# Layer 0 attention: the row maximum of unmasked score chunks by a ScalarE copy and a VectorE scan

## Chip, cores and metric

One core of one Trainium2 chip. The metric is the device time of one execution in microseconds (us), on the slowest core; here there is one. Engines are named as in the profile: PE (TensorE), DVE (VectorE), ACT (ScalarE), POOL (GpSimd), SP (SyncE).

## What is computed

Two transformer layers over x of shape 4 x 1024 x 128. Layer 0 is layer norm, causal attention with 16 heads of 8 channels, and a top-2 mixture of eight experts; layer 1 is another attention and another mixture. Only the attention of layer 0 is touched:

```
q = (x @ Wq).reshape(b, t, h, d) * d ** (-0.25)      # b 4, t 1024, h 16, d 8
k = (x @ Wk).reshape(b, t, h, d) * d ** (-0.25)
dot = einsum('bqhd,bkhd->bhqk', q, k), -inf where k is after q
out = einsum('bhqk,bkhd->bqhd', softmax(dot), v) @ Wo
```

Softmax needs, for each query row and head, a shift: the maximum over the keys that the row may see.

## The kernel before

Attention runs over 16 units, one for each batch and group of four heads (two row halves p of PE's array times two values of a). Each unit has two passes.

The first pass finds the row maxima. A unit is cut into 48 chunks (`CHUNKS`, L865 to L875): 128 queries of one head (block `qb`, 0 to 7) against up to 512 keys (`kt`, 0 or 1), `w` keys wide. Wide chunks (512) alternate with narrow ones (128, 256, 384). For each chunk PE runs one matmul into one of three PSUM banks (`first_pass`, L1004 to L1012; banks 0, 1 and 7 in turn, which the class `Uses` counts), and DVE takes the maximum along the keys (`reduce`, L1159 to L1169). Chunks that the diagonal crosses (32 of 48; eight of each width) go through `tensor_tensor_reduce` at L1166, which adds a strip with -1e30 above the diagonal and keeps the maximum; `dve` writes the sum to `masked`, where nothing reads it. The other 16 (query blocks 4 to 7 against the first 512 keys) have no mask and go through `tensor_reduce` at L1169. The maxima of `kt` = 1 lie in `late_maxima`; `make_shift` (L1182) merges them at L1187 and splits the negated maximum into three bf16 parts, which PE transposes (`turn_shift`) and SP writes as three more rows of `qs`, so that the second pass's matmuls subtract the maximum themselves.

The second pass of a unit has 12 steps (`STEPS`: query tile `qt`, key block `kb`). In each, PE computes transposed scores for two pairs of heads (`scores`, L1029; mask matmuls at L1044 and L1048 on the diagonal), ACT takes the exponential of each pair (L1139, 1024 wide at most), and PE multiplies with the values (`values`, L1052, L1064) one step later.

The order on every engine is written out by hand. While PE works on the second pass of one unit, it runs the first pass of later ones between its pieces: steps 0 to 5 carry the second 24 chunks of the next unit, steps 6 to 11 the first 24 of the unit after that (`cuts`, in five parts a step: after the first scores, after the second, twice behind a piece of the values, and at the end). DVE follows in the same order, with the output's division (`take_output`) after steps 1 and 5, the shift after step 5 and its copy after step 7. ACT has only the exponentials and a copy of the output (L1129) twice a unit. 72 chunks run before the first unit, with nothing beside them.

The semaphores around the change: PE's chunk waits for `bank_free` (L1009), which DVE raises once per chunk, in order, so that a chunk's matmul needs the chunk three uses earlier to be done; DVE waits for `max_ready`, which PE raises with the matmul (L1163); a score matmul waits for the exponential of two pairs earlier (`exp_done`, L1033); ACT waits for `score_ready`.

## Time and profile before

| | us |
|---|---|
| median of 3 runs | 1149.78 |
| lowest, highest | 1144.98, 1152.77 |
| the profiled execution | 1153.36 |
| its span | 1151.7 |

The span is what the profiler saw from the first to the last instruction; mean granted clock of PE 0.942 of its 2.4 GHz. Busy time of an engine is the union of its instructions; matmuls overlap each other, so a row's count times its mean is more than its busy time. A releaser is what ended an engine's idle time. Where several widths share a line, they are kept apart in the rows below.

### The profile page before, as it was taken

The page shows a single profiled execution, that of the slowest core. Times are in us where ns is not written, and L with a number is a line of the kernel's source. Part 1 is how long each engine was busy: PE and PEld are TensorE (multiplying, and loading weights), DVE is VectorE, ACT ScalarE, POOL GpSimd, SP SyncE. Part 2 cuts the span into 40 slices and gives each one's busy share as a digit, 9 for nine tenths or more (in the row PEclk, how much of TensorE's full clock was granted, in tenths as well). Part 3 has the DMA queues.
Part 4 walks back from the last instruction along what each step waited for, and adds up shares of the span by engine and source line. Part 5 has one row for each costly group of instructions (what it writes and reads, how often), then busy time and mean ns, then how long its engine had stood idle before and what let it go on. Part 6 is the DMA issues. An engine that isn't in the chain of part 4 may idle for free. (4 is left out here: it accounts for less than half of the span.)

```text
span 1151.7 us, 25794 instructions
## 1 busy us (share of the span) xinstructions
PE 1009.5 (88%) x8789; PEld 672.7 (58%) x8789; DVE 787.1 (68%) x2367; ACT 708.1 (61%) x1262; POOL 331.2 (29%) x458
## 2 busy tenths in 40 slices
PE   5968999999999999999869999958788887999974
PEld 3761333333333333333359999955566667999953
DVE  4759889888888887888138888748654333333356
ACT  4620466666666655666768888738734447777553
POOL 2031277500000000000003555530047721666620
PEclk9985799999999987999889999988989998999997
DMA  5531623231113111300416666341143343444252
GB/s 140 138 101 56 211 93 92 80 103 41 37 37 103 41 37 33 95 19 2 133 58 202 194 196 203 107 112 48 38 121 96 101 107 122 151 145 156 75 148 74
DMA packets 130390, 116.46 MB, mean 101 GB/s; under 512 B 26643, under 2 KB 115068, under 8 KB 130266
## 3 DMA queue, kind: packets, MB, share of 16 engines
q1 hardware_dynamic: 117466, 85.11, 26.5%
q0 software_dynamic: 11680, 29.36, 7.6%
q8 instruction: 70, 1.15, 0.4%
q10 hardware_dynamic: 1120, 0.40, 0.2%
q14 instruction: 54, 0.44, 0.1%
HBM read 74.35 MB, written 39.55 MB: 99 GB/s over the span
## 5 line engine op out<-in xcount | busy, mean ns | idle before, releaser
L1139 ACT ACTIVATE probs<-ps 128x1024 f32<-128x1024 f32 (+3 forms) x384 | 290.8, 813 | 196.8 <-PE ps L1048 137.1
L1166 DVE CUSTOM_DVE_ANT_0 masked<-ps,strip_q 128x384 bf16<-128x384 f32 (+3 forms) x512 | 233.2, 485 | 28.6 <-PE ps L1011 24.5
L1011 PE MATMUL ps<-ks,qs 48*128 48x512 bf16 (+3 forms) x768 | 230.6, 350 | 18.0 <-DVE maxima L1166 6.5
L1271 POOL DMA_INDIRECT y_rows<-y,places x156 | 155.6, 998 | 138.0 <-DVE y L1303 93.7
L1169 DVE TENSOR_REDUCE maxima<-ps 128x1 f32<-128x512 f32 x256 | 176.2, 688 | 25.8 <-PE ps L1011 23.0
L1064 PE MATMUL ps<-probs,vs 128*32 128x256 f32 (+3 forms) x2048 | 182.5, 432 | 0.3 <-ACT o_sb L1129 0.3
L1011 PEld LDWEIGHTS ps<-ks,qs 48*128 48x128 bf16 x768 | 63.8, 94 | 189.6 <-DVE maxima L1166 52.1
L1038 PE MATMUL ps<-qs,ks 51*128 51x512 bf16 (+3 forms) x768 | 155.5, 338 | 9.2 <-ACT probs L1139 7.4
L718 POOL DMA_INDIRECT x_slots<-XN,slot_of x128 | 125.1, 977 | 59.2 <-issue 37.7
L828 POOL COPY vs<-V 128x256 f32<-128x256 f32 x16 | 6.3, 405 | 249.5 <-PE ps L1064 249.4
L2119 ACT ACTIVATE hid<-ps,vec 128x256 f32<-128x256 f32 x156 | 59.1, 485 | 28.5 <-PE ps L1255 28.4
L2083 PE MATMUL ps<-ATT,hid 128*128 x624 | 73.0, 275 | 1.0 <-DVE y L1303 1.0
L1048 PE MATMUL ps<-half_mask_k,half_ident 64*128 64x128 bf16 x512 | 73.9, 217 | 0.0
L2083 PEld LDWEIGHTS ps<-ATT,hid 128*128 128x128 f32 x624 | 71.3, 192 | 1.2 <-issue 1.2
L1064 PEld LDWEIGHTS ps<-probs,vs 128*32 128x32 f32 x2048 | 41.8, 109 | 51.6 <-issue 41.8
L1044 PE MATMUL ps<-half_mask_k,half_ident 64*128 64x64 bf16 x512 | 69.4, 193 | 0.0
L1038 PEld LDWEIGHTS ps<-qs,ks 51*128 51x128 bf16 x768 | 44.9, 94 | 35.6 <-ACT probs L1139 22.5
L1255 PE MATMUL ps<-xt_parts,u_parts 128*128 128x256 f32 x468 | 62.9, 292 | 0.0
L1255 PE MATMUL ps<-z_parts,wg_parts 128*128 128x256 f32 x468 | 60.9, 286 | 1.7 <-issue 1.7
L2148 DVE TENSOR_TENSOR xt_parts<-xt,xt_parts 128x512 fp32r<-128x512 f32 (+1 forms) x20 | 13.6, 678 | 70.8 <-ACT xt_parts L2112 70.7
L1255 PE MATMUL ps<-xt_parts,w_parts 128*128 128x256 f32 x468 | 61.7, 289 | 0.0
L1255 PEld LDWEIGHTS ps<-xt_parts,w_parts 128*128 128x128 f32 x468 | 59.6, 198 | 0.2 <-DVE z L1518 0.2
(263 smaller groups left out, 1769.9 us busy)
## 6 DMA issues: line engine op xcount, KB each, us to landing
x_slots<-blank POOLq DMA_DIRECT2D x6, 1872.0 KB, 12.7
w<-in_L_ffn_w_dram SPq DMA_DIRECT2D x86, 128.0 KB, 2.8
wg<-in_L_ffn_wg_dram SPq DMA_DIRECT2D x39, 256.0 KB
picked<-in_L_ffn_w_dram SPq DMA_DIRECT2D x39, 256.0 KB
picked<-y_rows SPq DMA_DIRECT2D x32, 256.0 KB, 5.4
xs<-x_slots SPq DMA_DIRECT2D x19, 288.0 KB, 2.9
picked<-x_slots SPq DMA_DIRECT2D x19, 288.0 KB
qk_parts<-probs SPq DMA_DIRECT2D x36, 128.0 KB, 2.4
```

Of the source, the lines that this page charges most:

```text
L718: pool.indirect_dma_start(x_slots[layer], bass.IndirectOffsetOnAxis(ap=slot_of[:, k, n:n + 1], axis=0), XN[:, n, :], None, bounds_check=NG ...
L1011: pe.matmul(ps[:, bank, 0:w], qs[g][rows, a, qb * P:(qb + 1) * P], ks[g][rows, a, kt * TILE:kt * TILE + w], start=True, stop=True).then_in ...
L1038: m = pe.matmul(banks[p][:, 0:TILE - skip], ks[g][rows, pair, kb * P:(kb + 1) * P], qs[g][rows, pair, qt * TILE + skip:(qt + 1) * TILE], s ...
L1044: pe.matmul(banks[p][:, 0:HALF], half_ident[half, HALF:3 * HALF], half_mask_k[half, HALF:P], start=False, stop=False)
L1048: m = pe.matmul(banks[p][:, 0:P], half_ident[half, 0:P], half_mask_k[half], start=False, stop=True)
L1064: m = pe.matmul(ps[32 * h:32 * (h + 1), 6, lo:hi], vs[g][:, kb, 32 * h:32 * (h + 1)], probs[:, s % 2, 2 * (h % 2) + h // 2, lo - skip:hi - ...
L1139: act.activation(probs[:, s % 2, 2 * pair:2 * pair + 2, 0:w], ps[:, 2 + 2 * (k % 2):4 + 2 * (k % 2), 0:w], ACT.Exp)\
L1166: dve.tensor_tensor_reduce(masked[:, BANKS.index(bank), 0:w], ps[:, bank, 0:w], strip_q[:, TILE - w:], 1.0, NEG, ALU.add, ALU.max, accum_o ...
L1169: dve.tensor_reduce(dst, ps[:, bank, 0:w], AX.X, ALU.max).then_inc(bank_free, 1)
L1255: m = pe.matmul(out, a[:, i], b[:, j], start=start and n == 0, stop=stop and n == 2)
L1271: pool.indirect_dma_start(y_rows[layer], bass.IndirectOffsetOnAxis(ap=places[:, s % PLACES, j:j + 1], axis=0), y[:, s % 2, j, :], None, bo ...
L2083: m = pe.matmul(ps[:, 6, j * P:(j + 1) * P], hid[:, s % 2, f, j * P:(j + 1) * P], u2[:, bass.ds(expert[s, j // 2], 1), f, :].squeeze(1), s ...
```

## The change

For the 16 unmasked chunks of a unit, ACT copies keys 256 to 511 of the bank to SBUF (`half_row`, two buffers). DVE then runs one `tensor_tensor_scan` over 256 positions: at each, the running value becomes the maximum of itself, the lower half's value (from PSUM) and the upper half's (from `half_row`). The running values are written to `run`; each scan lies one column further left than the last, so that its last column, the chunk's maximum, stays. The masked chunk with `kt` = 1 of the same rows takes that column as the starting value of its own maximum, so `late_maxima` and the merge at L1187 are gone. The strip becomes bf16, and `masked` has two buffers in place of three, chosen by the number of the use. ACT takes its copies (`halves`) in the order of the chunks: those of a step's first two parts after its first exponential, those of the other three after its second. DVE has three new kinds of wait: for the use before the last (every chunk), for the copy (unmasked), and for the scan whose column it reads (masked, `kt` = 1).

```diff
-        strip_q = sb("strip_q", [P, TILE], F32)
+        strip_q = sb("strip_q", [P, TILE], BF16)
...
-            late_maxima = sb("late_maxima", [P, 2, 2, 2, BLK // 2], F32, c)
+            run = sb("run", [P, TILE // 2 + BLK], F32, c)
+            half_row = sb("half_row", [P, 2, TILE // 2], F32, c)
+            half_out = sem("half_out", c)
...
-            masked = sb("masked", [P, 3, TILE], BF16, c)
+            masked = sb("masked", [P, 2, TILE], BF16, c)
...
+            def is_uncovered(i):
+                p, a, qb, kt, w = CHUNKS[i]
+                return qb * P // TILE != kt
+
+            def uncovered_upto(i):
+                return sum(is_uncovered(j) for j in range(i))
+
+            UNCOVERED = uncovered_upto(NC)
...
+                def halves(uses, b, g, lo, hi):
+
+                    for i in range(lo, hi):
+                        n, bank = uses.take()
+                        if is_uncovered(i):
+                            act.wait_ge(max_ready, b * (GROUPS * NC) + g * NC + i + 1)
+                            act.activation(half_row[:, uncovered_upto(i) % 2, :], ps[:, bank, TILE // 2:TILE], ACT.Copy)\
+                                .then_inc(half_out, 1)
...
                             act.activation(probs[:, s % 2, 2 * pair:2 * pair + 2, 0:w],
                                            ps[:, 2 + 2 * (k % 2):4 + 2 * (k % 2), 0:w], ACT.Exp)\
                                 .then_inc(exp_done, 1)
+                            if more:
+                                first, end = (edges[0], edges[2]) if pair == 0 else (edges[2], edges[PARTS])
+                                halves(uses, bn, gn, off + first, off + end)
...
                 act.sem_inc(exp_done, 2)
                 act.sem_inc(o_out, 1)
+                uses = Uses(1)
+                halves(uses, 0, 0, 0, NC)
+                uses.take()
+                halves(uses, 0, 1, 0, HALFC)
...
+                run_uses = {}
+
+                def run_of(p, qb):
+
+                    at = BLK - 1 - 2 * (qb - BLK // 2) - p
+                    return run[:, at:at + TILE // 2]
+
                 def reduce(uses, b, g, lo, hi):
                     for i in range(lo, hi):
                         p, a, qb, kt, w = CHUNKS[i]
-                        bank = uses.take()[1]
-                        dve.wait_ge(max_ready, b * (GROUPS * NC) + g * NC + i + 1)
-                        dst = maxima[:, g % 2, p, a, qb:qb + 1] if kt == 0 else late_maxima[:, g % 2, p, a, qb - 4:qb - 3]
+                        n, bank = uses.take()
+                        dst = maxima[:, g % 2, p, a, qb:qb + 1]
                         if qb * P // TILE == kt:
-                            dve.tensor_tensor_reduce(masked[:, BANKS.index(bank), 0:w], ps[:, bank, 0:w], strip_q[:, TILE - w:], 1.0, NEG,
+                            dve.wait_ge(max_ready, b * (GROUPS * NC) + g * NC + i + 1)
+                            dve.wait_ge(bank_free, n - 1 + len(BANKS))
+                            earlier = NEG
+                            if kt > 0:
+                                dve.wait_ge(bank_free, run_uses[p, qb] + len(BANKS) + 1)
+                                earlier = run_of(p, qb)[:, TILE // 2 - 1:TILE // 2]
+                            dve.tensor_tensor_reduce(masked[:, n % 2, 0:w], ps[:, bank, 0:w], strip_q[:, TILE - w:], 1.0, earlier,
                                                      ALU.add, ALU.max, accum_out=dst).then_inc(bank_free, 1)
                         else:
-                            dve.tensor_reduce(dst, ps[:, bank, 0:w], AX.X, ALU.max).then_inc(bank_free, 1)
+                            run_uses[p, qb] = n
+                            dve.wait_ge(bank_free, n - 1 + len(BANKS))
+                            dve.wait_ge(half_out, (b * GROUPS + g) * UNCOVERED + uncovered_upto(i) + 1)
+                            dve.tensor_tensor_scan(run_of(p, qb), ps[:, bank, 0:TILE // 2], half_row[:, uncovered_upto(i) % 2, :],
+                                                   NEG, ALU.max, ALU.max).then_inc(bank_free, 1)
...
-                    cnt.mark(dve.tensor_tensor(late, late, late_maxima[:, g % 2].rearrange("x p a q -> x (p a) q"),
-                                               ALU.max))
-                    cnt.settle()
```

## Rows read from the trace of the kernel before

**Rows 1.** The page: span and part 1, busy time by engine

```profile
span 1151.7 us, 25794 instructions
...
PE 1009.5 (88%) x8789; PEld 672.7 (58%) x8789; DVE 787.1 (68%) x2367; ACT 708.1 (61%) x1262; POOL 331.2 (29%) x458
```

**Rows 2.** Windows: us, busy time of each engine (instructions), granted clock, DMA share, GB/s

```profile
86.40:121.90 35.50, 31.14 (x78) 7.67 (x80) 34.58 (x123) 0.00 (x0) 7.54 (x7) 0.54 0.31 92
...
298.10:312.40 14.30, 12.85 (x136) 5.26 (x128) 12.54 (x45) 9.82 (x16) 0.40 (x1) 1.00 0.27 70
...
298.10:326.90 28.80, 26.99 (x305) 11.04 (x297) 25.88 (x93) 18.94 (x28) 0.40 (x1) 1.00 0.14 37
...
423.00:443.00 20.00, 19.57 (x118) 5.90 (x122) 13.10 (x45) 8.00 (x9) 0.00 (x0) 0.51 0.06 12
```

**Rows 3.** Waits, 144 to 400 us: total us, times, longest

```profile
PEld ps L1011 <- DVE maxima L1166: 25.8, 52, 1.0
PEld ps L1011 <- DVE late_maxima L1166: 24.3, 45, 0.8
...
PEld ps L1011 <- DVE maxima L1169: 17.8, 44, 0.8
DVE maxima L1169 <- PE ps L1011: 12.4, 36, 0.5
```

**Rows 4.** Groups by form, DVE, 86 to 550 us

```profile
L1169 DVE TENSOR_REDUCE maxima<-ps 128x1 f32<-128x512 f32 x256 | 176.2, 688 | 25.8 <-PE ps L1011 23.0
L1166 DVE CUSTOM_DVE_ANT_0 masked<-ps,strip_q 128x512 bf16<-128x512 f32 x128 | 87.8, 686 | 6.6 <-PE ps L1011 6.6
L1166 DVE CUSTOM_DVE_ANT_0 masked<-ps,strip_q 128x384 bf16<-128x384 f32 x128 | 70.6, 552 | 8.3 <-PE ps L1011 6.4
L1166 DVE CUSTOM_DVE_ANT_0 masked<-ps,strip_q 128x256 bf16<-128x256 f32 x128 | 53.5, 418 | 12.2 <-PE ps L1011 10.4
L1166 DVE CUSTOM_DVE_ANT_0 masked<-ps,strip_q 128x128 bf16<-128x128 f32 x128 | 36.4, 284 | 1.5 <-PE ps L1011 1.1
...
L1187 DVE TENSOR_TENSOR maxima<-maxima,late_maxima 128x16 f32<-128x16 f32 x15 | 2.6, 175 | 0.5
```

**Rows 5.** Timeline, second half of a unit: start us, us, engine, line

```profile
314.30 0.29 DVE L1166 CUSTOM_DVE_ANT_0 masked<-ps,strip_q 128x128 bf16<-128x128 f32 x1
...
314.51 0.69 DVE L1169 TENSOR_REDUCE maxima<-ps 128x1 f32<-128x512 f32 x1
314.54 1.94 ACT L1139 ACTIVATE probs<-ps 128x1024 f32<-128x1024 f32 x2 [1.13 <-PE ps L1038]
...
314.68 0.38 PE L1011 MATMUL ps<-ks,qs 48*128 48x512 bf16 x1
...
315.45 0.69 DVE L1169 TENSOR_REDUCE maxima<-ps 128x1 f32<-128x512 f32 x1
...
320.62 1.51 ACT L1139 ACTIVATE probs<-ps 128x768 f32<-128x768 f32 x2 [1.09 <-PE ps L1048]
...
321.04 0.68 DVE L1169 TENSOR_REDUCE maxima<-ps 128x1 f32<-128x512 f32 x1
...
322.64 0.69 DVE L1169 TENSOR_REDUCE maxima<-ps 128x1 f32<-128x512 f32 x1 [0.46 <-PE ps L1011]
```

**Rows 6.** Groups by form, ACT, 86 to 590 us

```profile
L1139 ACT ACTIVATE probs<-ps 128x256 f32<-128x256 f32 x64 | 21.2, 381 | 16.0 <-PE ps L1048 15.8
L1129 ACT ACTIVATE o_sb<-ps 128x512 f32<-128x512 f32 x32 | 19.4, 605 | 0.5 <-PE ps L1064 0.5
```

**Rows 7.** Timeline, among the 72 chunks ahead of the first unit

```profile
100.15 0.68 DVE L1169 TENSOR_REDUCE maxima<-ps 128x1 f32<-128x512 f32 x1
...
101.09 0.68 DVE L1169 TENSOR_REDUCE maxima<-ps 128x1 f32<-128x512 f32 x1
```

**Rows 8.** Windows of 5 us around a fall of the clock

```profile
418.00:423.00 5.00, 4.46 (x54) 1.89 (x46) 4.30 (x15) 3.72 (x8) 0.00 (x0) 1.00 0.31 97
...
428.00:433.00 5.00, 5.00 (x31) 1.37 (x27) 3.73 (x16) 2.20 (x3) 0.00 (x0) 0.50 0.00 0
```

More of the change, by code:

```diff
@@ L1129, in take_output, with unit @@
                     act.activation(o_sb[:], ps[:, 6, :], ACT.Copy).then_inc(o_out, 1)
-                def unit(b, g, has_last=True):
+                def halves(uses, b, g, lo, hi):
[5 more added lines that the diff above has]
+                                .then_inc(half_out, 1)
+                def unit(b, g, has_last=True, has_next=True, has_after=True, missing=0):
                     u = b * GROUPS + g
+                    uses = uses_of(b, g, has_last, missing)
                     for s, (qt, kb) in enumerate(STEPS):
+                        edges = cuts[s]
+                        bn, gn, off = ahead_of(s, b, g)
+                        more = has_next if s < NS // 2 else has_after
                         w = TILE - max(0, kb - 4 * qt) * P
@@ L1148, in _ @@
                 act.sem_inc(o_out, 1)
+                uses = Uses(1)
+                halves(uses, 0, 0, 0, NC)
+                uses.take()
+                halves(uses, 0, 1, 0, HALFC)
                 unit(0, 0, has_last=False)
@@ L1153, in _ @@
                 for g in range(1, GROUPS):
-                    unit(BATCH - 1, g)
+                    unit(BATCH - 1, g, **ends[g])
                 take_output(BATCH - 1, GROUPS - 1, 1)
```

12 lines of the change are left out of this document (8 added, 4 removed).

## The prediction

> **What bounds the kernel now.** I read the page first: a span of 1151.7 us, with PE busy 88%, DVE 68% and ACT 61% of it [rows 1]. Those are averages over stages, so the view by windows comes next. The stage that the change touches runs from about 86 to 590 us, and inside it one unit of 28.8 us repeats: PE 26.99 us busy, DVE 25.88, ACT 18.94, at the full granted clock [rows 2]. Nothing else is close (POOL 0.40), so the unit is set by PE and DVE together, and ACT has some 10 us to spare. The reader is to see that neither PE nor DVE is full: they hold each other up.
>
> The waits say how. The loads of L1011 wait for DVE at three names (25.8 + 24.3 + 17.8 us in 256 us), while DVE's reduce of L1169 waits for PE for 12.4 us, 36 times [rows 3]. Those 256 us hold nine units, so some 142 reduces: three times of four the scores lay in PSUM already and DVE came to them from a backlog. With three banks that backlog is two chunks at most.
>
> What DVE spends: a TENSOR_REDUCE of 512 lasts 0.688 us, the masked pass 0.686, 0.552, 0.418 and 0.284 us by width [rows 4]. An instruction behind another starts 0.08 before that one's end (314.30 to 314.51 for a 128-wide pass of 0.29 us [rows 5]), so the costs from start to start are 0.61, 0.47, 0.34 and 0.21. A unit has 16 reduces, 8 masked passes of each width, and some 2.5 us for the output and the shift: 9.8 + 13.0 + 2.5 = 25.3 us, which is the busy time of the window.
>
> **The change, part by part.**
>
> *The scan in place of the reduce.* No row shows a scan. It walks 256 positions and takes in two values at each. From below, its cost is that of the masked 256-wide pass, which also reads PSUM and SBUF at one position per step: 0.418 us, 0.34 from start to start. From above, it is the reduce of 512: the same 512 values under one running maximum, 0.688 us, 0.61 from start to start [rows 4]. The ends are 0.27 us apart. I take the upper: the masked pass has no link from position to position, its maximum being kept beside the stream, while the scan must finish two chained maxima, and write the result, before the next position can use it. Of all rows the reduce is nearest in what is chained: 512 comparisons. So I count DVE's gain per unmasked chunk as nothing. Were the scan as cheap as the lower end, 16 x 0.27 = 4.3 us a unit would go; that is the first rival.
> The Trainium skill ("DVE: opcode table, instruction layouts, handler registers and perf-mode slots", section "6. Datapath and trigger behaviour") speaks against the change at this place: it says that the built-in tensor_tensor_scan routes its result back to an earlier stage and runs at half throughput. No row here shows it; by it the scan of 256 costs as much as a pass of 512 and the sum stays as it is below; by one position per step it would be the first rival's.
>
> *The copy on ScalarE.* Sixteen more instructions a unit. Bounds: the 128x256 Exp, 0.381 us, and the 128x512 copy, 0.605 us [rows 6]. I take 0.38, as the width is the same. ACT goes from 18.94 to about 25 us of 28.8: not full, but no longer idle when it is wanted. What is behind a copy on ACT is the Exp of the same or the next step (and the copy of o_sb); PE's next score matmul but one waits for that Exp. ACT idled 1.13 us ahead of the first Exp pair and 1.09 ahead of the third [rows 5], so delaying an Exp by 0.4 us costs nothing at first. The costly direction is the other: DVE now waits for the copy, the copy stands behind an Exp of 1.03 us, and DVE is the engine that PE waits for.
>
> *What the wait costs: eight chunks replayed.* I take the second half of a unit, 312.4 to 326.9 us, with its eight reduces (the first two and the last two stand in [rows 5]; the Exp pairs follow each other in step with them, about 3.0 us apart, later 2.4). A copy can start when its matmul has landed and ACT is out of the Exp ahead of it in its order; the scan follows 0.43 us later (0.38 and two hand-overs of some 0.05 between them, an estimate), or when DVE is free. New scan start, with the old one: chunk 4 at 314.68 (314.51), the copy not covered by backlog. Chunk 6 landed at 315.06, but ACT is in the Exp until 315.6: 315.98 (315.45). Chunk 8 waits for the second Exp: 317.23 (316.76). Chunk 10 is issued 0.44 late, as its bank is free late, and stands behind a whole Exp: 319.13 (318.20). Chunk 12 the same: 320.38 (319.29). Chunk 14 finds ACT idle: 321.27 (320.24). Chunk 16 is issued right behind the second score pair and waits for the first 768-wide Exp: 322.88 (321.04). Chunk 18: 324.00 (322.64). The thin steps that follow have nothing unmasked, but PE was the late one there already, so what is lost by then stays: some 1.4 us for this half. In the first half only some four of the eight chunks are queued behind an Exp as closely, and DVE has a little more idle time (12.54 busy of 14.3 [rows 2]): I take 0.9 us.
> L1011's 768 matmuls are 16 x 48 chunks. Of these, 72 run ahead of unit 0, which leaves 29 halves of 24: 14 of the second kind and 15 of the first. 14 x 1.4 + 15 x 0.9 = 33 us. If no backlog covered anything, all 232 chunks there would cost the whole 0.43 us at least: 100 us. If all were hidden: 0.
>
> *The 72 chunks ahead of the first unit*, 86.4 to 121.9 us, DVE 34.58 busy of 35.5, clock 0.54 [rows 2]. ACT is idle, so the copy costs 0.43 us. A matmul is released by the end of use n-3; with its load (0.1) and 0.38 us [rows 5], to which half the clock adds some 0.2, and then the copy, the next scan could start 1.1 us later, against 0.94 us for the reduce and the masked pass that run meanwhile [rows 7]. Over two pairs that is some 0.1 us for each of 24 chunks: +3 us (0 to 10).
>
> *The late maximum.* L1187 (0.175 us, 0.21 with its settle) goes, 15 times in the stage [rows 4]; the transpose of the shift waits behind it. -2 us (0 to -3).
>
> *The narrower strip and two masked buffers.* The masked pass reads f32 from PSUM, one position per step: from 128 to 512 wide it grows by 0.402 us in 384 [rows 4], 1.05 ns each. Its other stream in bf16 leaves that as it is, so nothing either way.
>
> *The added waits on DVE.* The one for use n-2 was met before use n-1 began. The last masked chunk needs a scan that is four uses old. Nothing; queued behind them would be the next pass and, on PE, the matmul for its bank. The wait for the copy is the one priced above.
>
> **The sum.** 33 + 3 - 2 = +34 us. The profiled execution took 1153.36 us around its span of 1151.7, so 1187 on its scale; it lies 3.6 us above the median of the runs shown, 1149.78, so I forecast 1184 us as a median. Its own range is 1166 (half the lag) to 1208 (1.7 times the lag).
>
> **The rivals.**
>
> *Faster: the scan takes one position per step.* Then 16 x 0.27 = 4.3 us of DVE time go per unit, against about 2.3 us of lag; PE's own 26.99 busy of 28.8 allows at most 1.8 us a unit, 26 us in all. I take -20 us: 1130 us. For it: every two-stream row of DVE here runs so. Against it: none of them chains. Chance 0.09.
>
> *No change: the copies fit into ACT's gaps and the lag is made good.* ACT's gaps of about 1 us ahead of each Exp pair are wide enough for a copy, and if PE, pushed back, also issues its chunks later against the Exps, the copies stop meeting them. The lag would be given back in the thin steps: +0 to 10 us, 1155 us. Against it: DVE's waits for L1011 are 47.5 us in the whole stage (23.0 and four terms that add up to 24.5 [rows 4]), and that is all its slack. Chance 0.13.
>
> *Much slower: the granted clock falls more often.* Once in mid-stage PE had half its clock, 1.2 GHz in place of 2.4, from 423 to 443 us: 0.51 [rows 2], behind 5 us in which it was busy 4.46 [rows 8]. In those 20 us, PE issued 118 matmuls [rows 2] where the usual unit has 305 in 28.8: work of 11.1 us, so the fall cost 9 us. A PE that idles 3 us more per unit may meet this in every second unit: 7 more falls, +63 us on the forecast, 1247 us. For it: the first stretch, where matmuls are sparse, is at half clock throughout. Against it: the unit of [rows 2] ran at full clock with 1.8 us idle, and in [rows 8] the clock fell behind 5 us of which 0.54 were idle. Chance 0.10; one or two more falls (+9 to 18) are inside the forecast's upper half.
>
> **How the numbers follow.** The forecast has 0.68, the rivals 0.09, 0.13 and 0.10. The range of 8 in 10 leaves out the faster case and the worst of the slow ones: 1158 to 1230 us. About 1% is what a measurement of this kernel can tell from no change. Faster by over 1%: the first rival, 0.09. Within 1%: the second rival and a sliver of the forecast's low end, 0.14. Slower: 0.77.
>
> **What would show it.** The scan's mean: near 0.69 us bears the first step out, near 0.42 sinks the forecast. ACT's copies: 256 at 0.38 us, ACT at some 25 us a unit. New waits of the scan for the copy, 50 us or more in total, and longer waits of L1011's loads for DVE. A unit of 30.5 to 31.5 us in place of 28.8, its first half growing less. The first 72 chunks 3 us longer. The count of windows at half clock tells the last rival. A unit that stays at 28.8 us with the scan at 0.69 would mean that I counted lag that PE's own work hides.

## The result and the profile after

| | before | after |
|---|---|---|
| median, us | 1147.38 (4 runs) | 1281.3 (4 runs) |
| lowest, highest | 1143.83, 1152.77 | 1263.82, 1286.49 |
| profiled execution | 1153.36 | 1281.4 |
| mean granted clock in it | 0.942 | 0.858 |

The change makes the kernel 1.112 times as long, 95% interval [1.107, 1.118]. The forecast was 1184 us with a range to 1230, so the direction was right and the size far off. The profiled executions differ by 128 us. Here and below a ratio leaves out the runs that took over 1.5% longer than the fastest run of the same kernel, while a median holds them all.

The page of the kernel after, its span and busy times (against [rows 1], DVE is busy 20 us longer and ACT 84):

```profile
span 1279.7 us, 26802 instructions
...
PE 1106.4 (86%) x8789; PEld 689.6 (54%) x8789; DVE 806.7 (63%) x2351; ACT 792.1 (62%) x1518; POOL 330.7 (26%) x458
```

The groups by form of the same kernel, for DVE, answer to [rows 4]. Columns are as there:

```profile
L1221 DVE TENSOR_TENSOR_SCAN run<-ps,half_row 128x256 f32<-128x256 f32 x256 | 176.8, 691 | 125.5 <-ACT half_row L1148 122.1
L1215 DVE CUSTOM_DVE_ANT_0 masked<-ps,strip_q,run 128x512 bf16<-128x512 f32 x64 | 47.8, 747 | 0.0
L1215 DVE CUSTOM_DVE_ANT_0 masked<-ps,strip_q 128x512 bf16<-128x512 f32 x63 | 43.5, 690 | 9.7 <-PE ps L1022 9.7
...
L1215 DVE CUSTOM_DVE_ANT_0 masked<-ps,strip_q,run 128x128 bf16<-128x128 f32 x64 | 21.0, 328 | 0.3
L1215 DVE CUSTOM_DVE_ANT_0 masked<-ps,strip_q 128x128 bf16<-128x128 f32 x64 | 18.4, 287 | 6.9 <-PE ps L1022 6.9
```

The scan lasts 0.691 us, the reduce that it replaces 0.688. Its idle time is the new thing: 122.1 us, spent until a copy L1148 was there. The masked passes that take their start value from `run` (a pointer to one value per partition) are longer than those with a constant, by 0.057 us at 512 wide and 0.041 at 128.

The same windows as in [rows 2], but cut from one copy of the output on ACT to the same one a unit later. They are seven of the 13 units of the kernel after, and the sum of all 13 is the last row:

```profile
137.11:178.35 41.24, 38.22 (x300) 13.52 (x297) 27.49 (x89) 24.12 (x43) 29.12 (x30) 0.67 0.24 78
178.35:214.98 36.63, 32.66 (x300) 11.66 (x297) 26.97 (x89) 24.09 (x43) 25.93 (x30) 0.81 0.26 80
214.98:255.14 40.16, 37.03 (x300) 13.10 (x297) 27.45 (x89) 24.09 (x44) 9.02 (x10) 0.70 0.16 47
255.14:290.71 35.57, 31.46 (x300) 11.62 (x297) 26.97 (x89) 24.09 (x43) 1.84 (x2) 0.86 0.26 75
...
404.73:437.56 32.83, 28.44 (x300) 11.08 (x297) 26.67 (x89) 23.90 (x44) 1.83 (x2) 1.00 0.26 79
437.56:478.76 41.20, 38.18 (x300) 13.45 (x297) 27.45 (x89) 24.08 (x43) 0.40 (x1) 0.67 0.15 37
...
591.10:632.58 41.48, 38.33 (x302) 13.55 (x300) 27.39 (x89) 24.24 (x44) 0.00 (x0) 0.67 0.10 17
137.11:632.58 495.47, 448.39 (x3866) 161.28 (x3864) 353.03 (x1157) 313.01 (x548) 71.99 (x80) 0.77 0.17 48
```

Units of 32.83 us at full clock stand beside units of 35.6 to 41.5 with the granted clock down to 0.67, which is a mixture of its two levels, 1.2 and 2.4 GHz. In the kernel before, cut in the same way, 12 of the 13 units had a clock of 1.00 and 28.8 to 29.1 us, and one had 36.15:

```profile
249.68:278.44 28.76, 26.95 (x298) 11.05 (x297) 25.85 (x91) 18.90 (x27) 0.40 (x1) 1.00 0.21 56
...
422.28:458.43 36.15, 34.88 (x298) 12.65 (x297) 26.78 (x91) 18.94 (x27) 0.40 (x1) 0.72 0.11 29
...
133.91:516.24 382.33, 358.37 (x3862) 145.15 (x3861) 337.78 (x1171) 245.88 (x340) 71.99 (x80) 0.97 0.22 63
```

That splits the loss. The 13 units take 495.47 us against 382.33, 113.1 more. At full clock it would be 13 x (32.83 - 28.77) = 53 us. The rest is clock: 495.47 - 13 x 32.83 = 69 us above full-clock units, against 382.33 - 13 x 28.77 = 8 before, so 60 us. The other 15 us of the 128 lie outside these units: 5 of them in the 72 chunks ahead of unit 0 (first chunk at 84.7, first scores at 125.0 us; before 85.8 and 121.1), the rest in the last units.

The waits inside the one full-clock unit, 404.73 to 437.56 us, in the form of [rows 3]:

```profile
DVE run L1221 <- ACT half_row L1148: 5.6, 11, 1.2
PEld ps L1022 <- DVE run L1221: 5.4, 11, 0.8
PEld ps L1022 <- DVE maxima L1215: 5.0, 11, 0.8
```

DVE is busy 26.67 us of it and waits 5.6 us for the copy: together 32.3 of 32.83. In the kernel before DVE had 2.9 us of idle time in each unit. Now it has none that is free, and L1022's matmuls wait behind it.

### The profile page after: what moved, and what is told of

Its sections match the earlier page's. It is cut to its first block and busy times, and to the rows that moved or that the text cites. A ratio compares the mean times of both kernels' runs of the same rounds, so it can differ in the third digit from the quotient of the medians.

```text
span 1279.7 us, 26802 instructions
## 1 busy us (share of the span) xinstructions
PE 1106.4 (86%) x8789; PEld 689.6 (54%) x8789; DVE 806.7 (63%) x2351; ACT 792.1 (62%) x1518; POOL 330.7 (26%) x458
## 3 DMA queue, kind: packets, MB, share of 16 engines
q8 instruction: 70, 1.15, 0.4%
## 5 line engine op out<-in xcount | busy, mean ns | idle before, releaser
L1163 ACT ACTIVATE probs<-ps 128x1024 f32<-128x1024 f32 (+3 forms) x384 | 300.3, 816 | 129.4 <-PE ps L1059 65.3
L1022 PE MATMUL ps<-ks,qs 48*128 48x512 bf16 (+3 forms) x768 | 269.9, 402 | 43.5 <-DVE run L1221 19.5
L1221 DVE TENSOR_TENSOR_SCAN run<-ps,half_row 128x256 f32<-128x256 f32 x256 | 176.8, 691 | 125.5 <-ACT half_row L1148 122.1
L1075 PE MATMUL ps<-probs,vs 128*32 128x256 f32 (+3 forms) x2048 | 223.7, 520 | 0.3 <-ACT o_sb L1140 0.3
L1022 PEld LDWEIGHTS ps<-ks,qs 48*128 48x128 bf16 x768 | 66.7, 99 | 269.5 <-DVE maxima L1215 130.7
L1049 PE MATMUL ps<-qs,ks 51*128 51x512 bf16 (+3 forms) x768 | 177.2, 384 | 4.6 <-ACT probs L1163 4.4
L1148 ACT ACTIVATE half_row<-ps 128x256 f32<-128x256 f32 x256 | 99.7, 390 | 110.8 <-PE ps L1022 108.2
L1215 DVE CUSTOM_DVE_ANT_0 masked<-ps,strip_q,run 128x384 bf16<-128x384 f32 (+3 forms) x256 | 130.0, 538 | 12.0 <-PE ps L1022 10.5
L1215 DVE CUSTOM_DVE_ANT_0 masked<-ps,strip_q 128x512 bf16<-128x512 f32 (+3 forms) x256 | 117.5, 478 | 23.5 <-PE ps L1022 22.3
L1059 PE MATMUL ps<-half_mask_k,half_ident 64*128 64x128 bf16 x512 | 79.1, 228 | 0.0
L1049 PEld LDWEIGHTS ps<-qs,ks 51*128 51x128 bf16 x768 | 51.0, 100 | 29.2 <-ACT probs L1163 12.8
```

The costliest lines, as they stand in the source:

```text
L1022: pe.matmul(ps[:, bank, 0:w], qs[g][rows, a, qb * P:(qb + 1) * P], ks[g][rows, a, kt * TILE:kt * TILE + w], start=True, stop=True).then_in ...
L1049: m = pe.matmul(banks[p][:, 0:TILE - skip], ks[g][rows, pair, kb * P:(kb + 1) * P], qs[g][rows, pair, qt * TILE + skip:(qt + 1) * TILE], s ...
L1059: m = pe.matmul(banks[p][:, 0:P], half_ident[half, 0:P], half_mask_k[half], start=False, stop=True)
L1075: m = pe.matmul(ps[32 * h:32 * (h + 1), 6, lo:hi], vs[g][:, kb, 32 * h:32 * (h + 1)], probs[:, s % 2, 2 * (h % 2) + h // 2, lo - skip:hi - ...
L1148: act.activation(half_row[:, uncovered_upto(i) % 2, :], ps[:, bank, TILE // 2:TILE], ACT.Copy)\
L1163: act.activation(probs[:, s % 2, 2 * pair:2 * pair + 2, 0:w], ps[:, 2 + 2 * (k % 2):4 + 2 * (k % 2), 0:w], ACT.Exp)\
```

## The experiments

Two ways to explain 4.1 us a unit at full clock were left: DVE's waiting, or what ScalarE and DVE do more. A third question was how far the clock is a consequence. A table of all runs first. "Full clock" is the shortest usual unit at a clock of 1.00, and "clock" is the mean over 13 units, both from windows like those above. "PE idle" is PE's idle time in the 4.5 us around step 4's copy of the output (3.5 us ahead of its start to 1 us behind it), and "falls" are the units, of 13, that ran at half clock 3 us behind it; the section on a busier PE says why that place. All but the ratio come from one profiled execution of each kernel. Each ratio is to runs of the kernel before made beside it, whose median was 1147.4 to 1149.8 us.

| run | ratio to before [95%] | full clock, us | clock | PE idle, us | falls |
|---|---|---|---|---|---|
| before | 1 | 28.77 | 0.97 | 0.64 | 1 |
| after | 1.112 [1.107, 1.118] | 32.83 | 0.77 | 1.15 | 12 |
| side_parts | 1.014 [1.008, 1.020] | 29.10 | 0.91 | 0.63 | 4 |
| scan_no_copy | 1.017 [1.011, 1.022] | 29.08 | 0.94 | 0.64 | 4 |
| copies_unawaited | 1.043 [1.038, 1.049] | 29.71 | 0.87 | 1.04 | 7 |
| scores_twice | 1.129 [1.121, 1.137] | 34.51 | 0.85 | 0.87 | 6 |
| copies_earlier | 1.091 [1.082, 1.100] | 31.51 | 0.82 | 1.15 | 10 |
| no_pointer | none; 1229.5 to 1282.1 us | 32.66 | 0.77 | 1.17 | 11 |
| dve_plus_8 | 1.011 [1.003, 1.019] | 29.07 | 0.94 | 0.64 | 3 |
| dve_plus_16 | 1.013 [1.008, 1.018] | 29.13 | 0.96 | 0.60 | 2 |
| delay_alone | 1.110 [1.103, 1.118] | 32.79 | 0.78 | 1.06 | 10 |
| short_copy | 1.058 [1.050, 1.067] | 31.20 | 0.83 | 0.95 | 8 |
| cheap_pass | 1.074 [1.065, 1.084] | 31.80 | 0.83 | 1.11 | 8 |
| cheap_pass_no_copy | 0.989 [0.983, 0.995] | 28.39 | 1.00 | 0.57 | 0 |

**The parts that are neither copy nor scan**

```diff
-                        if is_uncovered(i):
-                            act.wait_ge(max_ready, b * (GROUPS * NC) + g * NC + i + 1)
-                            act.activation(half_row[:, uncovered_upto(i) % 2, :], ps[:, bank, TILE // 2:TILE], ACT.Copy)\
-                                .then_inc(half_out, 1)
...
-                            dve.wait_ge(half_out, (b * GROUPS + g) * UNCOVERED + uncovered_upto(i) + 1)
-                            dve.tensor_tensor_scan(run_of(p, qb), ps[:, bank, 0:TILE // 2], half_row[:, uncovered_upto(i) % 2, :],
-                                                   NEG, ALU.max, ALU.max).then_inc(bank_free, 1)
+                            dve.wait_ge(max_ready, b * (GROUPS * NC) + g * NC + i + 1)
+                            dve.tensor_reduce(run_of(p, qb)[:, TILE // 2 - 1:TILE // 2], ps[:, bank, 0:w], AX.X, ALU.max).then_inc(bank_free, 1)
```

> The changed kernel without its copies and its scan: DVE reduces all 512 columns of an unmasked chunk again, straight after the matmul, into the column that the scan would leave. What stays of the change is the pointer start value of 256 masked passes (they measured 0.04 to 0.08 us more than those with a constant), the bf16 strip, two masked buffers, the waits for earlier uses, and no merge of late maxima. Theory 1 (the loss is the wait of DVE for ScalarE's copy, and a PE that idles for it and loses its clock): 1145 to 1160 us, clock above 0.92, since 256 x 0.06 = 15 us more of DVE work are spread over the units and 3 us go. Theory 2 (DVE's own new costs make it the bound): over 1200 us.

The median was 1168.6 us, 1.4% over before, somewhat above what Theory 1 gave. A unit at full clock is 0.33 us longer. The pointer passes are as long here as in the kernel after, 4 x (0.057 + 0.078 + 0.062 + 0.041) = 0.95 us of DVE work a unit by the rows of the kernel after, and DVE's slack takes most of that. The 13 units take 22 us more than before, of which 13 x 0.33 = 4 at full clock; the clock fell in four units, against one.

**The scan without the copy**

```diff
+                pool.memset(half_row[:], 0.0).then_inc(fixed_set, 1)
...
-                        if is_uncovered(i):
-                            act.wait_ge(max_ready, b * (GROUPS * NC) + g * NC + i + 1)
-                            act.activation(half_row[:, uncovered_upto(i) % 2, :], ps[:, bank, TILE // 2:TILE], ACT.Copy)\
-                                .then_inc(half_out, 1)
...
-                            dve.wait_ge(half_out, (b * GROUPS + g) * UNCOVERED + uncovered_upto(i) + 1)
+                            dve.wait_ge(max_ready, b * (GROUPS * NC) + g * NC + i + 1)
```

> The changed kernel with the scan, but beside a constant buffer of zeros in place of the copy: ScalarE copies nothing and DVE waits only for the matmul. The upper 256 keys of each unmasked chunk are left out of the maximum. Theory 1 (the wait for the copy is the cause): 1145 to 1165 us, the same as the side parts alone, since the scan measured 0.691 us against 0.688 for the reduce. Theory 2 (the scan holds DVE or the bank longer than its row shows): over 1200 us. The scan at 0.69 us also beside nothing that ScalarE does; if it is faster here, its length came from the other stream.

1169.6 us, somewhat above Theory 1's range too, and no different from the side parts. The groups by form of DVE in this kernel:

```profile
L1220 DVE TENSOR_TENSOR_SCAN run<-ps,half_row 128x256 f32<-128x256 f32 x256 | 176.1, 688 | 33.6 <-PE ps L1025 28.5 <-DVEq L1254 2.6 <-DVE maxima L1214 1.0
```

So the scan takes 0.688 us with ScalarE out of the way too: two values at each of 256 positions cost what 512 positions do. In place of the reduce, the scan neither gains nor loses anything.

**The copies without the wait**

```diff
-                            act.activation(half_row[:, uncovered_upto(i) % 2, :], ps[:, bank, TILE // 2:TILE], ACT.Copy)\
-                                .then_inc(half_out, 1)
+                            done = (b * GROUPS + g) * UNCOVERED + uncovered_upto(i) - 1
+                            if done > 0:
+                                act.wait_ge(half_out, done)
+                            act.activation(half_row[:, uncovered_upto(i) % 2, :], X[:, 0:2, :].rearrange("p a d -> p (a d)"), ACT.Copy)\
+                                .then_inc(half_out, 1)
...
-                            dve.wait_ge(half_out, (b * GROUPS + g) * UNCOVERED + uncovered_upto(i) + 1)
-                            dve.tensor_tensor_scan(run_of(p, qb), ps[:, bank, 0:TILE // 2], half_row[:, uncovered_upto(i) % 2, :],
-                                                   NEG, ALU.max, ALU.max).then_inc(bank_free, 1)
+                            dve.wait_ge(max_ready, b * (GROUPS * NC) + g * NC + i + 1)
+                            dve.tensor_reduce(run_of(p, qb)[:, TILE // 2 - 1:TILE // 2], ps[:, bank, 0:w], AX.X, ALU.max).then_inc(bank_free, 1)
```

> The side parts with DVE's reduce of 512, and all 256 copies on ScalarE at the places and behind the matmuls that the change gives them, but of 256 columns of X in SBUF, and nobody waits for them. So ScalarE has the load and the order of the changed kernel, and DVE has no wait for it. Theory 1 (DVE's wait for the copy): 1150 to 1175 us, clock above 0.9. Theory 3 (the copies hold up the Exps, whose lateness holds PE): above 1220 us, and PE's scores waiting for Exps several times as long as before.

1198.7 us: more than Theory 1 allowed, far less than Theory 3 asked. 30 us over the side parts is what the load and the order on ScalarE cost by themselves, 0.6 us a unit at full clock and the rest through a clock of 0.87 against 0.91. Most of the loss is still missing, and what this kernel lacks is the wait (and copies that read PSUM; from SBUF they take 0.417 us, not 0.390). delay_alone, below, tests the wait without them.

**The same lateness, made by DVE itself**

This one starts from the kernel before: one more DVE instruction ahead of each unmasked reduce.

```diff
+                            dve.tensor_reduce(filler[:, i // 2 % 2, 0:1], X[:, 0:3, :].rearrange("p a d -> p (a d)"), AX.X, ALU.max)
                             dve.tensor_reduce(dst, ps[:, bank, 0:w], AX.X, ALU.max).then_inc(bank_free, 1)
```

> The kernel before, with a reduction of 384 columns of X in SBUF on DVE between the wait for the matmul and each unmasked reduce: about 0.45 us later each, which is what a scan waited for the copy on average (122 us over 256). ScalarE has nothing new. Theory 1 (DVE's lateness is the loss, whoever causes it; up to some 3 us a unit vanish in its waits, the rest is paid one for one and then again through the clock): 16 x 0.45 = 7.2 us, less 3: units of 32 to 33.5 us at full clock, 1245 to 1285 us at a clock near 0.86. Theory 5 (it takes ScalarE's part, the order or its late Exps): under 1210 us.

1274.1 us: inside the range given, and the same ratio as the change, 1.110 against 1.112, from a kernel in which ScalarE has nothing new. Groups by form, DVE, then two units, one at full clock and one not:

```profile
L1171 DVE TENSOR_REDUCE maxima<-ps 128x1 f32<-128x512 f32 x256 | 174.0, 680 | 0.0
L1170 DVE TENSOR_REDUCE filler<-X 128x1 f32<-128x384 f32 x256 | 140.3, 548 | 27.6 <-PE ps L1012 25.1
```

```profile
405.96:438.75 32.79, 28.25 (x298) 11.02 (x297) 32.20 (x107) 19.07 (x27) 1.83 (x2) 1.00 0.25 76
...
507.14:547.74 40.60, 38.20 (x298) 13.47 (x297) 33.45 (x107) 19.13 (x28) 0.40 (x1) 0.66 0.10 26
```

The filler lasts 0.548 us and 0.46 from start to start, so DVE comes 7.4 us later a unit. It is busy 32.20 of 32.79 us. What DVE does in the time is the same to PE, be it work or waiting. The unit at full clock and the mean clock are those of the change, and the 13 units take 485.56 us against 495.47. So lateness of DVE by this much is enough for the whole loss. It also means that the parts do not add up: the side parts alone cost 1.4%, the copies 3% more, and DVE's lateness alone as much as the whole change.

**Smaller doses of it**

In place of that filler stands a copy of 128x16. dve_plus_8 has it where i % 4 == 0, ahead of eight unmasked reduces a unit, and dve_plus_16 ahead of all 16:

```diff
+                            if i % 4 == 0:
+                                dve.tensor_copy(filler[:, i // 2 % 2], ident[:, 0:16])
                             dve.tensor_reduce(dst, ps[:, bank, 0:w], AX.X, ALU.max).then_inc(bank_free, 1)
```

> The kernel before, with a 128x16 copy from SBUF to SBUF on DVE ahead of every other unmasked reduce: 8 more DVE instructions a unit, some 0.1 us each, nothing on ScalarE. Theory 1 with the clock (each us that DVE is late costs a us at full clock, and falls of the clock of 7.4 us each on top, as one in 15 units before and three in the side parts): units of 29.3 to 29.8 us at full clock, 1155 to 1175 us. Theory 4 (the clock has nothing to do with PE's waiting for DVE): 28.8 + 0.8 x 14.5 units, so 1150 to 1162 us at the clock of before, 0.94.

> The same copy ahead of every unmasked reduce: 16 a unit. Theory 1 with the clock: units of 30 to 30.8 us at full clock and more falls than with 8 copies, 1175 to 1215 us at a clock below 0.92. Theory 4: 1165 to 1178 us at the clock of before.

The medians were 1162.9 and 1165.1 us. Both missed Theory 1 at full clock: 29.07 and 29.13 us in place of 29.3 to 29.8 and 30 to 30.8. By their times, dve_plus_8 fits Theory 1 and dve_plus_16 only Theory 4, which keeps the clock out of it; but PE's idle time at step 4 had not grown here (0.64 and 0.60 us), so these two runs do not tell the theories on the clock apart. Twice the dose gave no more, 1.011 and 1.013. So the relation is not a line. DVE's 2.9 us of idle time in a unit take up most of a small addition (16 copies of 0.192 us raise its busy time by 1.05 us, and the unit by 0.36), and what goes beyond them is paid about in full. In delay_alone DVE had 7.4 us more by starts and 6.3 us by busy time (32.20 against 25.86), so 4.5 or 3.4 us went beyond the 2.9, and the unit grew by 4.0.

**The order on ScalarE, and the length of the copy**

In copies_earlier the first of a step's five parts of chunks goes ahead of the step's first Exp, the next two ahead of the second, and the last two behind it:

```diff
+                            if more:
+                                first, end = (edges[0], edges[1]) if pair == 0 else (edges[1], edges[3])
+                                halves(uses, bn, gn, off + first, off + end)
                             act.wait_ge(score_ready, u * (2 * NS) + k + 1)
...
-                            if more:
-                                first, end = (edges[0], edges[2]) if pair == 0 else (edges[2], edges[PARTS])
-                                halves(uses, bn, gn, off + first, off + end)
+                        if more:
+                            halves(uses, bn, gn, off + edges[3], off + edges[PARTS])
```

> The changed kernel with ScalarE's copies one place earlier in its order: the copy for a step's first part ahead of the first Exp, those for the second and third part ahead of the second Exp, the rest behind it. Theory 1a (DVE waits long because a copy stands behind a whole Exp): the wait of the scan for the copy falls from 122 us to 60 to 90, units at full clock from 32.8 us to 31 to 32, the time to 1200 to 1255 us. Theory 1b (the length of the copy itself and its hand-overs are the wait, or the Exps held up by PE's chunk matmuls cost as much): 1265 us or more.

1253.5 us, inside Theory 1a's range, with the wait for the copy at 87.1 us in place of 120.9 (waits, 122 to 680 us). Standing behind an Exp is a real part of the wait. As most copies still stand behind one in this order, the run does not say how large that part is.

In short_copy the copy moves 16 of the 256 columns; the scan keeps its length:

```diff
+                pool.memset(half_row[:], 0.0).then_inc(fixed_set, 1)
...
-                            act.activation(half_row[:, uncovered_upto(i) % 2, :], ps[:, bank, TILE // 2:TILE], ACT.Copy)\
-                                .then_inc(half_out, 1)
+                            act.activation(half_row[:, uncovered_upto(i) % 2, 0:16], ps[:, bank, TILE // 2:TILE // 2 + 16], ACT.Copy)\
+                                .then_inc(half_out, 1)
```

> The changed kernel, each copy cut to 16 of its 256 columns (the other 240 of the buffer stay zero, so keys 272 to 511 are left out of these maxima). Same order, same waits. Theory 1a (DVE waits mostly because the copy stands behind an Exp): the copy takes about 0.19 us in place of 0.39, the waits of the scan fall by a third, 1220 to 1250 us. Theory 1b (the copy's own length): the waits fall by half or more and the time is under 1210 us.

1224.9 us. The copy takes 0.187 us, half of 0.390, and the waits fall to 88.7 us by the same view, a quarter: nearer to Theory 1a. Even a copy of 16 columns leaves 5.8% of loss. The side parts make 1.4% of that; the hand-over and the place in the order remain too, and how the rest divides between them is not shown.

**The start value as a constant**

```diff
-                            if kt > 0:
-                                dve.wait_ge(bank_free, run_uses[p, qb] + len(BANKS) + 1)
-                                earlier = run_of(p, qb)[:, TILE // 2 - 1:TILE // 2]
```

> The changed kernel with a constant start value in the masked passes of the second 512 keys, and without their wait for the scan; the maximum over the first 512 keys of query blocks 4 to 7 is left out by that. 256 passes get back the 0.04 to 0.08 us each (0.96 us a unit). Theory 1: a small part of the loss, 1255 to 1285 us, units at full clock 32.3 against 32.8 us. Theory 2 (DVE's own new costs matter most once it is late): under 1240 us.

Its four runs took 1282.1, 1263.6, 1258.1 and 1229.5 us, at mean clocks of 0.854, 0.875, 0.878 and 0.913, too far apart for a ratio. Three lie in Theory 1's range and one in Theory 2's, so the time decides nothing. The unit at full clock is 0.17 us shorter, less than the 0.5 that Theory 1 gave, though DVE is busy 1.0 us less in it (25.70 us): its waits for the copy are 6.5 us there in place of 5.6, so most of what it saves is waited away. One and the same kernel differs by 53 us as its clock differs, some 9 us for each 0.01.

**A cheaper pass**, the price of the first rival

```diff
-                                earlier = run_of(p, qb)[:, TILE // 2 - 1:TILE // 2]
+                                earlier = late_max[:, p, a, qb - 4:qb - 3]
...
-                            dve.tensor_tensor_scan(run_of(p, qb), ps[:, bank, 0:TILE // 2], half_row[:, uncovered_upto(i) % 2, :],
-                                                   NEG, ALU.max, ALU.max).then_inc(bank_free, 1)
+                            dve.tensor_tensor_reduce(masked[:, n % 2, 0:TILE // 2], ps[:, bank, 0:TILE // 2], half_row[:, uncovered_upto(i) % 2, :], 1.0, NEG,
+                                                     ALU.add, ALU.max, accum_out=late_max[:, p, a, qb - 4:qb - 3]).then_inc(bank_free, 1)
```

> The changed kernel with its copies and waits, and in place of the scan a pass of the kind of the masked one over the 256 lower columns and the copy: it adds where the maximum would have to be taken, so the maxima of unmasked chunks are left out, but it walks one position per step, 0.42 us against 0.69. This is the price of the first rival, the scan at full rate: it gave 20 us faster than before, 1130. Theory 1 (the wait for the copy is the loss, the pass itself is not): the 4.3 us of DVE work that go are mostly spent waiting for the copy: 1200 to 1250 us, far above the first rival. The rival: under 1145 us.

> The same pass, but beside a buffer of zeros, with no copies on ScalarE and no wait for them; the unmasked maxima are left out. It says what 4.3 us less DVE work a unit are worth when nothing is paid for them. PE at 26.99 us busy of 28.8 allows 1.8 us a unit: 1115 to 1140 us, with a clock of 0.95 or more. If it stays at 1145 or above, DVE's time was not what set the unit before, and the change had nothing to win.

With the copy 1238.9 us, without it 1136.1. Groups by form of the first and of the second, then a unit of the second:

```profile
L1222 DVE CUSTOM_DVE_ANT_0 masked<-ps,half_row 128x256 bf16<-128x256 f32 x256 | 108.6, 424 | 157.1 <-ACT half_row L1149 156.2
```

```profile
L1221 DVE CUSTOM_DVE_ANT_0 masked<-ps,half_row 128x256 bf16<-128x256 f32 x256 | 108.2, 423 | 44.3 <-PE ps L1026 38.3 <-DVEq L1255 3.3 <-DVE maxima L1215 1.0
```

```profile
358.09:386.48 28.39, 26.45 (x297) 10.93 (x297) 22.66 (x106) 18.91 (x27) 0.40 (x1) 1.00 0.22 59
...
130.34:500.61 370.27, 346.98 (x3861) 142.57 (x3861) 299.59 (x1368) 245.84 (x340) 71.94 (x80) 1.00 0.23 67
```

The same pass of 0.42 us waited 156.2 us for copies in the one kernel and 38.3 us for PE in the other. With the copies, half of DVE's saving of 68 us turned into longer waits (156.2 us against 122.1), and even a pass at full rate lost 7%. Without them, the shorter passes and the side parts together leave DVE 2.9 us less busy (22.99 us in a usual unit against 25.86), and bring the unit from 28.77 to 28.39 us and the kernel 1.1%. DVE then has over 5 us of idle time in a unit and no longer sets it, yet PE still idles 1.7 us, as it did before (1.8): something else than DVE makes these gaps, and what it is stays open. That is all that there was to win.

**PE kept busier**

```diff
                         rows = slice(p * HALF, p * HALF + ROWS + 3)
+                        pe.matmul(banks[p][:, 0:TILE - skip], ks[g][rows, pair, kb * P:(kb + 1) * P],
+                                      qs[g][rows, pair, qt * TILE + skip:(qt + 1) * TILE],
+                                      start=True, stop=True)
+                    for p in range(2):
+                        rows = slice(p * HALF, p * HALF + ROWS + 3)
                         m = pe.matmul(banks[p][:, 0:TILE - skip], ks[g][rows, pair, kb * P:(kb + 1) * P],
```

> The changed kernel, with each score matmul of the second pass issued twice into its bank (the second overwrites the first): about 24 pairs of matmuls or some 3.8 us at full clock of PE work more per unit, in a kernel whose PE idles 4.4 us of each 32.8 us unit at full clock. Theory 1 in its clock half (a PE that idles loses its clock, and that is about half of the loss: units of 32.8 us at full clock against 37 on average): the clock comes back to 0.93 or more and the time falls to 1220 to 1250 us, though the kernel does more. Theory 4 (the clock falls by something else, or PE's lateness alone is the loss): 1285 to 1340 us, clock at 0.86 or below.

The time missed Theory 1's range and lies in Theory 4's: the four runs took 1294.8, 1376.8, 1303.1 and 1343.9 us, a median of 1323.5. The windows of the profiled execution, the one of 1294.8 us, say why:

```profile
184.12:228.47 44.35, 41.73 (x348) 16.45 (x346) 27.79 (x89) 24.71 (x43) 24.30 (x27) 0.69 0.20 62
...
528.03:562.54 34.51, 31.29 (x348) 13.66 (x346) 26.66 (x89) 24.18 (x43) 0.40 (x1) 1.00 0.13 32
...
139.78:641.45 501.67, 463.08 (x4488) 192.40 (x4486) 351.89 (x1157) 317.15 (x547) 71.94 (x80) 0.85 0.17 47
```

In this execution the clock was higher, 0.85 over 13 units in place of 0.77, though units at full clock are 1.7 us longer. More units stayed at full clock throughout (6 of 13, against 1). But where the clock fell, the added matmuls were slow as well, and the five units that it hit most took 42.7 to 44.4 us. Over all runs the rise is not shown: the clock of the whole execution was 0.890, 0.816, 0.885 and 0.844 here, and 0.858, 0.858, 0.880 and 0.849 in the kernel after. Neither theory's clock was met in the profiled one.

What it is that lowers the clock shows better in all traces together. Wherever the clock falls, it is nearly always at the same place of the unit, within 3 us behind the start of step 4's copy of the output (85 of 92 falls over the 13 units of 14 kernels), where the narrow steps 1 to 3 have just ended. Columns are as in [rows 2], with the granted clock third from the end. The first line of each pair below is the stretch around that copy, the second is 2 us later; the first pair is the one fall of the kernel before, the second a fall of the kernel after:

```profile
418.78:423.28 4.50, 3.86 (x44) 1.71 (x40) 4.22 (x13) 3.48 (x6) 0.00 (x0) 1.00 0.28 88
425.28:426.28 1.00, 0.93 (x7) 0.13 (x3) 0.47 (x1) 0.00 (x0) 0.00 (x0) 0.50 0.17 32
```

```profile
434.06:438.56 4.50, 3.35 (x32) 0.99 (x28) 3.79 (x11) 4.19 (x9) 0.00 (x0) 0.96 0.74 235
440.56:441.56 1.00, 1.00 (x10) 0.13 (x3) 0.67 (x2) 0.00 (x0) 0.00 (x0) 0.50 0.32 92
```

PE idles 0.64 us of the stretch in the kernel before and 1.15 in the kernel after, whether the clock then falls or not. The last two columns of the table put this beside the falls: 0 to 4 of 13 where PE idles 0.57 to 0.64 us there, 6 and 8 at 0.87 and 0.95, 7 to 12 at 1.04 to 1.17. scores_twice lies in the order, not beside it. This is an order over one profiled execution of each kernel, and chance remains in it (1 to 4 falls at the same 0.64 us); no run changed the idle time at this place alone. So the runs speak for PE's idling there as what brings the falls, without proving it, and the one run that added work saved no time by it.

## Why the prediction was right or wrong

*What bounds the kernel* held. DVE and PE hold each other up, and DVE's waits are its slack. The copies and the delay show it from one side, the run without copies from the other: with DVE relieved the unit gives back 0.4 us, less than the 1.8 that PE's busy time suggested, as PE goes on idling 1.7. (The 25.3 us that DVE's costs add up to were called the window's busy time; the window has 25.88.)

*The scan at the upper end, 0.688 us*: measured 0.691, where the pass of the same 256 positions without the chain takes 0.424. Another 256 positions at the 1.05 ns of the masked pass would bring that to 0.69. By this, the trace agrees with the Trainium skill ("DVE: opcode table, instruction layouts, handler registers and perf-mode slots", section "6. Datapath and trigger behaviour"), which says that the built-in scan runs at half throughput.

*The copy, 0.38 us*: measured 0.390. The scan was to start 0.43 us behind its copy's start and started 0.48 behind it (412.85 to 413.34 us in the rows below). ACT's load a unit was to be about 25 us and was 23.9.

*The replay of eight chunks* can be laid beside the trace. The scans of the second half in the full-clock unit, from the timeline of the kernel after:

```profile
413.34 0.69 DVE L1221 TENSOR_TENSOR_SCAN run<-ps,half_row 128x256 f32<-128x256 f32 x1
...
414.54 0.69 DVE L1221 TENSOR_TENSOR_SCAN run<-ps,half_row 128x256 f32<-128x256 f32 x1 [0.19 <-ACT half_row L1148]
...
415.86 0.69 DVE L1221 TENSOR_TENSOR_SCAN run<-ps,half_row 128x256 f32<-128x256 f32 x1 [0.31 <-ACT half_row L1148]
...
417.84 0.69 DVE L1221 TENSOR_TENSOR_SCAN run<-ps,half_row 128x256 f32<-128x256 f32 x1 [0.70 <-ACT half_row L1148]
...
419.03 0.69 DVE L1221 TENSOR_TENSOR_SCAN run<-ps,half_row 128x256 f32<-128x256 f32 x1
...
419.95 0.69 DVE L1221 TENSOR_TENSOR_SCAN run<-ps,half_row 128x256 f32<-128x256 f32 x1
...
421.54 0.69 DVE L1221 TENSOR_TENSOR_SCAN run<-ps,half_row 128x256 f32<-128x256 f32 x1 [0.65 <-ACT half_row L1148]
...
422.86 0.69 DVE L1221 TENSOR_TENSOR_SCAN run<-ps,half_row 128x256 f32<-128x256 f32 x1 [0.24 <-ACT half_row L1148]
```

Step 6's scores start at 409.64 us there and at 310.99 before, so 98.65 us are to be taken off. That gives 314.69, 315.89, 317.21, 319.19, 320.38, 321.30, 322.89 and 324.21. The replay had 314.68, 315.98, 317.23, 319.13, 320.38, 321.27, 322.88 and 324.00, so seven of eight within 0.1 us and the last 0.2 early. The lag of this half was given as 1.4 us. The Exps of steps 6 and 0 show what it was, in the timeline of ACT after and before:

```profile
410.14 1.94 ACT L1163 ACTIVATE probs<-ps 128x1024 f32<-128x1024 f32 x2 [2.67 <-PE ps L1049]
412.85 0.38 ACT L1148 ACTIVATE half_row<-ps 128x256 f32<-128x256 f32 x1 [0.77 <-PE ps L1022]
...
425.81 1.94 ACT L1163 ACTIVATE probs<-ps 128x1024 f32<-128x1024 f32 x2 [0.71 <-PE ps L1059]
```

```profile
311.48 1.94 ACT L1139 ACTIVATE probs<-ps 128x1024 f32<-128x1024 f32 x2 [1.83 <-PE ps L1038]
...
325.92 1.94 ACT L1139 ACTIVATE probs<-ps 128x1024 f32<-128x1024 f32 x2 [0.85 <-PE ps L1048]
```

425.81 - 410.14 = 15.67 us after, 14.44 before: 1.2 us.

*The first half* is the term that was mis-sized. It was given 0.9 us by likeness, "only some four of the eight chunks are queued behind an Exp as closely", and no chunk of it was replayed. It takes 32.83 - 15.67 = 17.16 us after, against 28.77 - 14.44 = 14.33: 2.8 us. Of the 5.6 us of waiting in the unit, 2.1 stand in the rows above and 3.5 fall in this half. From step 0's first Exp to step 4's copy of the output it grew by 1.7 us (11.75 against 10.06), and there two scans, behind the Exps of steps 1 and 2, waited 1.16 and 1.02 us for their copies. From there to step 6's first Exp it grew by 1.1 us (5.41 against 4.27), in which the gap ahead of that Exp went from 1.83 to 2.67; two scans waited 0.25 and 0.61 us, and the masked passes behind them are those with a pointer. The prediction also had this half growing less than the other; it grew more. With this term right, the lag would have been 14 x 1.2 + 15 x 2.8 = 59 us in place of 33, or 1210 us: inside the range given, but still 71 us short of the median.

*The clock* is the step that failed. The forecast priced it at nothing in its sum, and at 0.10 as a rival with 7 more falls, 63 us. The runs showed 60 us in 13 units, from 11 more falls (12 against 1). The rival named the mechanism, and its price came out nearly right by two errors against each other: fewer falls than came, and 9 us for each, where the one fall before cost 7.4 (the unit of 36.15 us) and the 11 cost 5.5 on average. Its chance was far too low, and even its 1247 us left out what the first half added. It was argued away by a unit of 1.8 us of idle PE that kept its clock, though the change was forecast to add more idle time than that. Where in the unit PE would idle was not asked; all but two of the 12 falls began less than 1.5 us behind step 4's copy.

With both terms as measured, the sum closes: 59 us of lag, 60 of clock and 5 for the 72 chunks on top of 1153.36 are 1277 us, where the profiled execution took 1281.4.

*The pointer start values* were not priced: 0.95 us of DVE work a unit, of which most was hidden, 1.4% with the other side parts. The late maximum's -2 us cannot be seen beside it. *The 72 chunks*: 3 us given, 5 measured.

*The rivals.* The faster one was closed off by the scan's 0.691 us, and would have failed even without that. "No change" needed the copies to meet ACT's gaps; moving them earlier took 34 us off the waits and left 9%.

What stays open: whether a change of PE's idle time behind the narrow steps alone would bring the clock back, and what makes PE's last 1.7 us of idle time in a unit. Of the 3% that the copies on ScalarE cost with nobody waiting for them, the traces show the place. Counted from step 6's first Exp, the Exps of a full-clock unit of copies_unawaited (370.17 us) and of side_parts (359.19 us) start within 0.03 us of each other up to step 0. Step 1's come 0.3 us later and step 4's copy of the output 0.9 later, where copies stand ahead of both; 0.3 us is made good by the next step 6. That is the 0.6 us a unit, and PE's idle time at step 4 goes from 0.63 to 1.04 us with it, and the falls from four to seven.

## What to carry to other kernels

Two engines that hand buffers to each other have as much slack as the idle time of the later one in a period, here 2.9 us. Add up what a change puts on that engine, waits included, and count everything beyond the slack as lost: of 3.4 to 4.5 us beyond it, 4.0 came. Moving a part of an engine's work to a third engine in series does not relieve it: the hand-over, the third engine's order and its own instruction all stand in the bottleneck's time. Where TensorE would idle more, look for falls of its granted clock in the trace before, price one, and put it in the sum; here it doubled the loss. Look at which place of the period they begin, and what the change adds to PE's idle time there. A replay of the queue gave most starts to 0.1 us, so replay all of the period, not half of it.

## What the runs showed of the hardware

- A scan over 256 positions with two inputs: 0.691 us; a two-input pass without the chain, 0.424; a reduce of 512, 0.688.
- The masked pass with its start value behind a pointer: 0.747 us against 0.690 with a constant at 512 wide, 0.328 against 0.287 at 128.
- A copy on ScalarE from PSUM: 0.187 us for 16 columns, 0.390 for 256; from SBUF 0.417 for 256. The Trainium skill ("ScalarE: Activation LUTs", section "What ACT_TABLE_LOAD costs") gives 186 ns plus 0.833 ns a column for an ACTIVATE with immediate scale and bias. By it, an estimate, 16 and 256 columns take 199 and 399 ns; the copies from PSUM lie 12 and 9 ns below that, the one from SBUF 18 above.
- PE's granted clock, in one kernel run four times: 0.854 to 0.913, and 1282 to 1230 us with it.
- In 14 kernels, 85 of 92 falls of the granted clock from 1.00 to 0.50 began within 3 us behind the same instruction of the unit; PE's idle time around it was 0.57 to 0.64 us where 0 to 4 of 13 units fell, and 1.04 to 1.17 us where 7 to 12 did.
